# A transformer block on eight cores: experts of group 0 in one run, half of the probability transposes by DMA

## The edit

Group 0 now runs all of its eight experts before group 1 begins, and input tiles 4 to 6 are loaded behind the weights of experts 4 to 6, with tile 7 after tile 6. Tiles 8 to 11 have no `xt` step any more, so that they are transposed by DMA. In head pairs 4 to 7 of both attention turns the three `pt` steps become `ptd`: SyncE issues a DMA transpose of the block from `Pb` to `PT` once the exponentials are done. `Wo` is loaded in two halves, the second with the first residual tiles, the first in the third group.

```diff
@@ def head_pair(seg, hp, g):
     yield ("score", seg, hp, 0)
+    if not early:
+        yield ("ptd", seg, hp, 0)
...
-    if hp >= 1:
+    if 1 <= hp <= 4:
         yield ("pt", seg, hp - 1, 2)
     yield ("score", seg, hp, 1)
+    if not early:
+        yield ("ptd", seg, hp, 1)
...
-    yield ("pt", seg, hp, 0)
+    if early:
+        yield ("pt", seg, hp, 0)
     yield ("score", seg, hp, 2)
+    if not early:
+        yield ("ptd", seg, hp, 2)
...
-    yield ("pt", seg, hp, 1)
+    if early:
+        yield ("pt", seg, hp, 1)
@@ def attention(seg, g):
-        if seg == 0 and hp == 4:
-            yield ("w", "wo")
...
-    yield ("pt", seg, 7, 2)
@@ def first_groups():
-    yield ("w", "e23")
+    yield ("w", "e27")
     yield ("ugh", 0, "s1")
     yield ("uuh", 0, "s1")
     yield from unit(0, "s0")
     yield ("router", 0)
...
     yield from unit(0, 0)
+    yield ("gate", 0)
+    for e in range(1, 5):
+        yield from unit(0, e)
+    yield from ln(4)
+    yield from unit(0, 5)
+    yield from ln(5)
+    yield from unit(0, 6)
     yield ("xt", 4)
...
     yield ("xt", 5)
+    yield from ln(6)
+    yield ("ln_stat", 7)
+    yield from unit(0, 7)
+    yield ("ln_norm", 7)
+    yield ("w", "w3")
+    yield ("ugh", 1, "s0")
+    yield ("uuh", 1, "s0")
+    yield ("xt", 6)
+    yield ("xt", 7)
     yield ("gb", 0)
...
+    yield ("ugh", 1, "s1")
+    yield ("uuh", 1, "s1")
+    yield from unit(1, "s0")
+    yield from unit(1, "s1")
+    yield ("router", 1)
     yield ("w", "x8")
...
+    yield from unit(1, 0)
+    yield ("rank", 1)
+    yield from unit(1, 1)
+    yield ("gate", 1)
+    yield ("w", "res")
     yield ("hg", 0, 0)
...
@@ def third_group():
+        if e == 3:
+            yield ("w", "wo")
@@ sync
                 for n in range(8):
-                    if n == 4:
-                        sy.wait_ge(d_sh[0], 16)
-                    elif n == 5:
-                        sy.wait_ge(d_sh[1], 16)
-                    elif n == 6:
-                        sy.wait_ge(d_wgu[0], 16)
+                    if n in (4, 5, 6):
+                        sy.wait_ge(d_wgu[n], 16)
...
+                    elif st == "ptd":
+                        seg, hp, slot = at
+                        n = 8 * seg + hp
+                        k = 3 * n + slot
+                        _j0, _j1, p0, p1 = blocks(slot)
+                        sy.wait_ge(a_exp, exps_done(k))
+                        sy.wait_ge(p_av, 2 * (n - 1))
+                        sy.dma_start_transpose(
+                            out=PT[:, n % 2, p0:p1, :],
+                            in_=Pb[:, k % NPB, 0:p1 - p0, :].rearrange("p b k -> p (b k)")).then_inc(d_p[2 * slot + n % 2], 16)
@@ gpsimd
                         elif what == "res":
                             load_res(0)
                             load_res(1)
+
+                            gp.dma_start(out=Wo[:, 4:8], in_=dwo[4:8].rearrange("k p c -> p k c")).then_inc(d_wo, 16)
@@ tensor, av
+                        for slot in ((0,) if half == 0 else (1, 2)):
+                            t_.wait_ge(*(pt_free(n, slot) if hp < 4 else by_dma(n, slot)))
@@ scalar, score
-                        if k >= NPB:
-                            s.wait_ge(p_pt, k - NPB + 1)
+                        m = 8 * seg + hp - 1
+                        if m >= 0:
+                            s.wait_ge(*(by_dma(m, slot) if m % 8 >= 4 else (p_pt, 3 * place(m) + slot + 1)))
```

More of the change, by code:

```diff
@@ L219, in first_groups @@
     yield ("router", 0)
-    yield ("ln_stat", 4)
     yield from unit(0, "s1")
-    yield ("ln_norm", 4)
-    yield ("ln_stat", 5)
     yield ("rank", 0)
-    yield ("ln_norm", 5)
     yield from unit(0, 0)
+    yield ("gate", 0)
[5 more added lines that the diff above has]
+    yield from unit(0, 6)
     yield ("xt", 4)
-    yield ("gate", 0)
-    yield ("w", "e47")
-    yield from unit(0, 1)
     yield ("xt", 5)
-    yield ("gb", 0)
@@ L233, in first_groups @@
[L233 to L238, removed]
-    yield ("w", "x8")
-    yield from unit(0, 3)
-    yield ("xt", 7)
+    yield from ln(6)
[7 more added lines that the diff above has]
+    yield ("xt", 7)
+    yield ("gb", 0)
+    yield ("ugh", 1, "s1")
+    yield ("uuh", 1, "s1")
@@ L242, in first_groups @@
+    yield from unit(1, "s0")
+    yield from unit(1, "s1")
+    yield ("router", 1)
+    yield ("w", "x8")
+    yield from unit(1, 0)
[3 more added lines that the diff above has]
+    yield ("w", "res")
     yield ("hg", 0, 0)
-    yield from unit(0, 4)
-    yield ("router", 1)
     yield ("hg", 0, 1)
[L246 to L251, removed]
+    yield from unit(1, 2)
@@ L252, in first_groups @@
     yield ("gb", 1)
-    yield from unit(0, 5)
     yield ("hg", 0, 2)
[L255 to L260, removed]
-    yield from ln(9)
[L262 to L272, removed]
+    yield ("hg", 0, 3)
@@ L273, in first_groups @@
+    yield from ln(8)
+    yield from unit(1, 3)
+    yield from down(0)
+    yield from ln(9)
     yield from unit(1, 4)
     yield from down(1)
-    yield ("xt", 11)
+    yield from ln(10)
     yield from unit(1, 5)
-    yield ("hg", 1, 2)
[L278 to L282, removed]
+    yield ("hg", 1, 0)
+    yield from down(2)
+    yield from ln(11)
+    yield from unit(1, 6)
+    yield ("hg", 1, 1)
+    yield from down(3)
@@ L283, in first_groups @@
+    yield from ln(12)
+    yield from unit(1, 7)
+    yield ("hg", 1, 2)
     yield ("hg", 1, 3)
@@ L504, in exps_done, with place, by_dma, pt_free @@
             return 8 * (k // 3) + (4, 6, 8)[k % 3]
-        def pt_free(k):
-            return (a_pt, k // 3 + 1) if k % 3 == 2 else (v_pt, 2 * (k // 3) + k % 3 + 1)
+        def place(n):
+            return 4 * (n // 8) + n % 8
+        def by_dma(n, slot):
+            return d_p[2 * slot + n % 2], 16 * (2 * (n // 8) + (n % 8 - 4) // 2 + 1)
+        def pt_free(n, slot):
+            return (a_pt, place(n) + 1) if slot == 2 else (v_pt, 2 * place(n) + slot + 1)
         def x_of(n):
@@ L528, in build_nc @@
         d_g = [sem(f"d_g{i}") for i in range(2)]
+        d_p = [sem(f"d_p{i}") for i in range(6)]
         d_bias = sem("d_bias")
@@ L714, in _ @@
                             load_wgu(1)
[L715 to L719, removed]
+                        elif what == "e27":
+                            for e in range(2, 8):
                                 load_wgu(e)
@@ L739, in _ @@
                             gp.wait_ge(p_uu, U_NO[(1, 7)] + 1)
-                            gp.dma_start(out=Wo[:], in_=dwo.rearrange("k p c -> p k c")).then_inc(d_wo, 16)
+                            gp.dma_start(out=Wo[:, 0:4], in_=dwo[0:4].rearrange("k p c -> p k c")).then_inc(d_wo, 16)
                         elif what == "att1":
@@ L824, in _ @@
                         t_.wait_ge(d_sh[k], 16)
-                        t_.wait_ge(a_tr, 2)
+                        t_.wait_ge(a_tr, tr_copied(4 * g + 1))
                         bank_wait(b)
@@ L879, in _ @@
                                 if t == 0 and h == 0:
-                                    t_.wait_ge(d_wo, 16)
+                                    t_.wait_ge(d_wo, 32)
                                     t_.wait_ge(a_ot, 8 * SEG_OF[g] + 8)
@@ L944, in _ @@
                         ins.then_inc(p_pt, 1)
-                        free[b] = pt_free(k)
+                        free[b] = pt_free(k // 3, slot)
                     elif st == "av":
@@ L949, in _ @@
                         b = BANK[step]
+                        for slot in ((0,) if half == 0 else (1, 2)):
+                            t_.wait_ge(*(pt_free(n, slot) if hp < 4 else by_dma(n, slot)))
                         if half == 0:
-                            t_.wait_ge(v_pt, 2 * n + 1)
                             t_.wait_ge(a_v, 8 * seg + (4 if hp < 4 else 8))
@@ L954, in _ @@
                                 t_.wait_ge(g_one, 1)
-                        else:
-                            t_.wait_ge(v_pt, 2 * n + 2)
-                            t_.wait_ge(a_pt, n + 1)
                         bank_wait(b)
@@ L1126, in _ @@
                         _j0, _j1, p0, p1 = blocks(slot)
-                        v.wait_ge(p_pt, 3 * n + slot + 1)
+                        v.wait_ge(p_pt, 3 * place(n) + slot + 1)
                         if n == 0:
@@ L1224, in _ @@
                         _j0, _j1, p0, p1 = blocks(slot)
-                        s.wait_ge(p_pt, 3 * n + slot + 1)
+                        s.wait_ge(p_pt, 3 * place(n) + slot + 1)
                         if n == 0:
```

## The computation

```python
xn = layernorm(x)                                  # x: (4, 8192, 1024) f32
# attention on every 4th token: segments of 2048 tokens, 512 attended, 16 heads of 64, causal
q, k, v = split(xn[..., ::4] @ w_in.T + b_in)
att = softmax(mask(q @ k.T / 8)) @ v @ w_out.T + b_out      # zero for the other tokens
# two shared units and 8 routed experts of width 128, every expert computed for every token
w = softmax(xn @ wr), the 6 largest kept, divided by their sum
ffn = silu(xn @ ws1) * (xn @ ws2) @ ws3 + sum_e w[e] * (silu(xn @ w1[e]) * (xn @ w2[e])) @ w3[e]
out = x + att + ffn
```

## Where the time went without the edit

| | |
|---|---|
| median of 3 runs | 635.51 us (635.46 to 638.15) |
| profiled execution | 635.68 us, span of the slowest core 634.1 us |
| TensorE matmuls busy | 610.7 us (96%) |
| VectorE, ScalarE, GpSimd busy | 325.0, 178.4, 96.7 us |
| granted TensorE clock, mean of a core | 0.994 to 0.998 |
| DMA share, 0 to 20, 20 to 40, 40 to 60, 60 to 80 us | 0.94, 1.04, 1.04, 1.07 |
| DMA share, 286 to 324 and 510 to 550 us (late head pairs) | 0.24, 0.01 |

### One profiled run, no edit

One profiled execution on the slowest core, in us unless ns is written; L12 is line 12 of the kernel. 1 busy time (PEld: TensorE's weight loads), 2 busy tenths in 40 slices (PEclk: granted clock), 3 DMA queues, 4 the chain that ended last, 5 costly groups with the idle time before them and its releaser, 6 DMA issues.

```text
span 634.1 us, 11713 instructions; the slowest of 8 cores (631.0 to 634.1 us)
## 1 busy us (share of the span) xinstructions
PE 610.7 (96%) x3818; PEld 297.9 (47%) x3818; DVE 325.0 (51%) x637; ACT 178.4 (28%) x313; POOL 96.7 (15%) x170
## 2 busy tenths in 40 slices
PE   7879989999999999999999999999999999999995
PEld 3634444444445555555444444444555555444442
DVE  4573654453345664566745262634765465632332
ACT  2131221011135544554101100114455555201100
POOL 4140212311102212000122112201211000011001
PEclk9999999999999999999999999999999999999998
DMA  9999955899528999900197919904996200064014
GB/s 186 198 183 250 204 183 167 165 150 274 174 35 168 207 208 163 154 2 2 36 254 193 161 42 213 275 26 106 210 241 144 35 1 1 2 200 134 0 36 164
DMA packets 48553, 87.93 MB, mean 139 GB/s; under 512 B 23904, under 2 KB 24048, under 8 KB 47472
## 3 DMA queue, kind: packets, MB, share of 16 engines
q0 software_dynamic: 24560, 69.29, 49.3%
q1 hardware_dynamic: 23936, 17.90, 13.8%
HBM read 87.70 MB, written 16.84 MB: 165 GB/s over the span
## 4 chain that ended last, share of the span: by engine, by line
PE 77%; DMA 9%; DVE 6%; issue 3%; ACT 2%; POOL 1%; DVEq 0%; SPq 0%; POOLq 0%; ACTq 0%
PE PS L851 33%; PE PS L875 21%; PE PS L896 7%; PE PS L883 4%; PE PS L908 4%; DMA XF<-x 2%; DMA Wsh<-wsh 2%; PE PS L943 2%; PE PS L927 2%; DMA Vs<-gates 2%; DVE nmx L1120 2%; DMA Wv<-x 2%; PE PS L930 2%; ACT Pb L1217 1%; PE PS L963 1%
## 5 line engine op out<-in xcount | busy, mean ns | idle before, releaser
L851 PE MATMUL PS<-XN,Wgu 128*128 128x512 bf16 x896 | 198.9, 379 | 2.2 <-DMA Wgu<-wgu 2.2
L851 PEld LDWEIGHTS PS<-XN,Wgu 128*128 128x128 bf16 x896 | 86.5, 98 | 103.0 <-issue 2.8
L875 PE MATMUL PS<-W,HT 128*128 128x512 bf16 x448 | 105.8, 379 | 2.8 <-DVE HT L1085 2.8
L1176 ACT ACTIVATE sil<-PS 128x512 bf16<-128x512 f32 x62 | 36.9, 597 | 209.6 <-PE PS L851 194.9
L1217 ACT ACTIVATE Pb<-PS,nmx 128x128 bf16<-128x128 f32 (+3 forms) x128 | 58.7, 525 | 84.5 <-DVE nmx L1120 84.5
L1101 DVE TENSOR_TENSOR res<-PS,res 128x512 f32<-128x512 f32 x64 | 43.8, 691 | 73.7 <-PE PS L875 35.7
L875 PEld LDWEIGHTS PS<-W,HT 128*128 128x128 bf16 x448 | 42.9, 98 | 51.3 <-issue 3.4
L896 PE MATMUL PS<-XN,Wqk 128*128 128x512 bf16 x256 | 59.8, 379 | 0.0
L697 POOL TENSOR_TENSOR rs<-ve,mhalf 128x1 f32<-128x1 f32 x32 | 20.5, 639 | 214.1 <-DVE ve L995 214.1
L1120 DVE TENSOR_REDUCE nmx<-PS 128x2 f32<-128x256 f32 (+1 forms) x64 | 50.9, 817 | 3.5 <-PE PS L930 3.1
L765 POOL DMA_DIRECT2D out<-res x31 | 17.0, 549 | 213.9 <-DVE res L1101 213.9
(11 more groups left out here) (102 smaller groups left out, 555.6 us busy)
## 6 DMA issues: line engine op xcount, KB each, us to landing
res<-x POOLq DMA_DIRECT2D x32, 512.0 KB, 8.4
out<-res POOLq DMA_DIRECT2D x31, 512.0 KB, 5.2
XF<-x POOLq DMA_DIRECT2D x24, 512.0 KB, 11.2
Wqk<-wqk POOLq DMA_DIRECT2D x16, 512.0 KB, 8.0
G<-gates SPq DMA_DIRECT2D x7, 1024.0 KB, 10.8
Wgu<-wgu POOLq DMA_DIRECT2D x8, 512.0 KB, 15.6
Wv<-wv POOLq DMA_DIRECT2D x4, 1024.0 KB, 14.8
W<-w POOLq DMA_DIRECT2D x1, 2560.0 KB, 32.0
```

The costliest lines, as they stand in the source:

```text
L851: ins = t_.matmul(PS[:, b, t0:512], w[:, ci, c0:c0 + P], xn[:, ci, t0:512], start=(ci == 0), stop=(ci == CI - 1))
L875: ins = t_.matmul(PS[:, b, :], h_of(g, u)[:, P * t:P * (t + 1)], W3[:, k, cols], start=(k == 0), stop=(k == 9 and not attended))
L1176: s.activation(out=sil[:, i % NSIL, :], in_=PS[:, BANK[step], :], func=AF.Silu).then_inc(a_sil, 1)
```

## Timing with the edit

New time over old: 1.0113, so slower.

The changed kernel took 643.27 us (median of 4 runs, 642.52 to 644.09) against 635.49 us before: ratio 1.0113, 95% interval 1.0088 to 1.0139. It is slower by 7.8 us, where 625 us was predicted. (Medians here are of all runs and ratios of undisturbed runs alone; beside the several experiments the kernel before took 635.5 to 639.6 us, so these are compared by their ratios.)

A forecast was written before the change was run, and what follows sets the result against it. TensorE was taken to bound the kernel, busy for 610.7 of 634.1 us. 635.5 us, less 12.5 for probability transposes, plus 5 for new waits, less 3 at the start, gave 625 us, range 617 to 633 us.

The forecast's parts named there:

- Four tiles of group 2 are now transposed by DMA too, 1.8 us less of TensorE: At the start: transposes of four group 2 input tiles leave TensorE for DMA, saving 1.8 us of TensorE time.
- 10.4 us in the middle: Middle landing time of the before kernel's DMA transposes as large as the largest new one, mostly beside heavy transfers.
- A gain of 3 us for all of the start: At the start: shorter waits for Wgu and gated HT and fewer TensorE transposes, against later tiles, gain 3 us.
- tiles 4 to 7 and W3 come later: At the start: these input tiles and W3 arrive later, counted within the 3 us gain for the whole start.
- the DMA engines stay full until 80 us: At the start: the later tiles and W3 travel on DMA engines that are full until 80 us.
- 12.5 us less for the probabilities' transposes on TensorE: In attention: half of the 320 probability transposes leave TensorE, saving at most 12.8 us plus some idle time, counted as 12.5 us.
- 5 us of new waits at the ends of the turns: At each attention segment's end, TensorE waits 2 to 3 us for the DMA transpose, twice, say 5 us.
- nearly idle: In the late head pairs: the DMA engines have little traffic, so a new transpose lands in about 6 us.
- The price given for the slower side: Strongest way to a slower kernel: new transposes land after 10.4 us and the start loses time; 642 us, chance of slower 0.08.
- six waits of 1.5 us: In the slower case: six inner attention products each wait 1.5 us for probability transposes landing after 10.4 us.
- two of 7 us: In the slower case: two last attention products each wait 7 us for probability transposes landing after 10.4 us.
- 5 us at the start: In the slower case: the start loses 5 us to the late input tiles.

## Looking back

### Why the prediction was wrong

**The main cause.** The kernel is 7.8 us slower because TensorE now waits 7.5 to 12.1 us, by core, for four input tiles. The change takes the transposes of input tiles 8 to 11, those of group 2, off TensorE and, by its new order, has these tiles ready about 18 us later than before (tile 8 normalized at 88.9 us, against 71.0 us). A DMA transpose there lands up to 23 us after its issue, and the tile buffer holds two, so the first matmul of group 2 waits on every core, and the matmuls behind it then run in part at the lower clock (5.44 us for 16, against 3.62). Both halves are needed. With TensorE transposing these tiles in the new order the ratio to the kernel before fell from 1.0113 to 1.0005. In the kernel before, with these four transposes alone given to the DMA, it was 0.9996. With DMA and the new order of the experts, but tile 8 normalized at 71.5 us, it was 1.001, with at most 0.9 us of that wait left, though the transposes landed as late as 28.2 us after their issue. Of the 12.9 us lost between the first and the fifth output product, 8.8 went with the transposes back on TensorE (49.0 to 40.2 us); the other 4.1 stayed with the rest of the new order.

**"Four tiles of group 2 are now transposed by DMA too, 1.8 us less of TensorE": the step that failed.** The prediction booked these transposes as pure gain. It had the landing time, 10.4 us in the middle and 20.1 us at most, and used it for the attention alone. It did not work out when tiles 8 to 11 would be normalized and when TensorE needs them: on the profiled core the first transpose is issued at 89.8 us and TensorE is ready for group 2 at 114.7 us, 25 us for two rounds of landings.

**A gain of 3 us for all of the start, though tiles 4 to 7 and W3 come later: wrong by 14 us.** Up to the first output product the start did gain, 1.5 us in the median; the wait for the expert weights went. Between the first and the fifth output product it lost 12.9 us. Part of the lateness starts far ahead: GpSimd issues W3, the experts' output weights, and the inputs of tiles 8 and 9 behind the statistics of tile 7, which now come at 60 us, where the kernel before had issued both by 50 us. In between the DMA engines are mostly idle; on core 0 of the changed kernel, then of the kernel before:

```profile
50.00:60.00 10.00, 6.74 (x38) 3.53 (x37) 7.31 (x16) 2.64 (x3) 1.09 (x2) 0.83 0.37 125
```

```profile
50.00:60.00 10.00, 9.95 (x76) 4.63 (x76) 2.34 (x5) 1.19 (x2) 0.04 (x1) 1.00 1.01 303
```

The DMA share (last but one) is 0.37 against 1.01. The loads that were not made there are made between 60 and 110 us, under the transposes. That the DMA engines stay full until 80 us was read off the old order and didn't hold in the new one. That the late inputs cost by themselves shows with TensorE transposing: a wait of 4.3 us for tiles 8 and 10 stayed on the slowest core.

**12.5 us less for the probabilities' transposes on TensorE, 5 us of new waits at the ends of the turns: near in sum by luck, wrong in its parts.** The 160 transposes were 12.8 us of busy time, as predicted. They had overlapped with the matmuls beside them, so that on core 3 the busy time of the two turns fell by 9.0 us (255.0 to 246.0) and the turns by 8.1 us; the median core gained 6.6 us, against 7.5 forecast, since two errors cancel. The new waits at the ends of the turns didn't come: a transpose of the late pairs landed in 3.0 us in the median, not 6, and TensorE waits there for VectorE instead, 0.98 us on the profiled core. The landings taken from tiles that travel beside heavy loads were too long for quiet engines. They were not too long for pair 4 of the first turn. The prediction read "nearly idle" from 286 to 324 us, while pair 4's transposes are issued from 251 to 263 us on the profiled core, where the DMA share is 1.16 to 1.28; they landed after 14.0 to 19.9 us.

**What took part of even that: a longer end, and the slowest core.** Kept alone, with the start as before, the attention part gave a ratio of 0.9937, some 4 us, while the median core's turns were 6.5 us shorter. The prediction had no term for the end of the kernel: GpSimd's last DRAIN took 7.17 us on every core of all seven kernels that transpose probabilities by DMA, against 5.46 us in the kernel before, and the span ends right behind it, so 1.7 us are lost. In the kernel before with tiles 8 to 11 alone given to the DMA it took 5.5 us, so four more transposes do not lengthen it; whether the 24 others or their six new semaphores do wasn't tried. On some cores more goes where the first late transposes land late: in the run with the attention part alone three landed after 13.7 to 17.6 us on one core, TensorE waited 5.4 us for them, and that core's turns were no shorter than before; in the changed kernel the slowest core lost 3.0 us to landings of 14.0 to 19.9 us. In all seven kernels every landing above 6 us is one of the first four of the first turn. With eight cores the time is that of the unluckiest one. Which transfer holds such a transpose up wasn't tried.

**The price given for the slower side** was 642 us, near the 643.27 us measured, but by luck. Its own terms (12.5 us saved, six waits of 1.5 us, two of 7 us, 5 us at the start) add up to 651 us, not 642. And it came by another way: late transposes of the probabilities at the products that then did not wait, and 5 us for the late tiles, where the start lost 11.4 us in all. The chance of 0.08 was too low because the path from the tile loads to group 2 was never walked through.

**Rivals that fell.** The 1 MB broadcast of group 1's gates ahead of the transposes: moved behind them, tile 8's still landed after 20.1 us and the ratio was 1.0245. The earlier half of the attention's output weights: moved to the third group, the wait for the tiles stayed (4.4 to 21.2 us by core), at a ratio of 1.0218. On the cores that lost most in these two runs, tiles 10 and 11 landed after 18 to 19 us as well, where the changed kernel had 4 to 9 us; which loads do that, and how much each adds to a landing, stays open.

### What to carry to other kernels

When work goes from an engine to DMA, the engine's time saved is the small number. First write down when the data is ready, when its reader comes, how many transfers the buffers let run at once, and the landing time of the stretch where the transfer will run, not of a neighbouring one; here 1.8 us were saved, against a wait of 7.5 to 12.1 us. And when an order changes, walk through the issues behind it too: a load that an in-order queue issues behind some other engine's result moves with that result, and DMA engines that idle for 10 us early are missed later.

### What was not expected of the hardware

A DMA transpose takes more of the DMA engines than its bytes say. Counted packet by packet in the trace of the changed kernel, the 256-byte packets, nearly all of them of transposes, moved 11.6 MB on core 0, and by the time that they took this is 95.6 us of the 16 engines: 121 GB/s, and 110 to 135 GB/s on the eight cores. The loads and stores of the software queue moved 69.29 MB in 305.2 us: 227 GB/s, and 224 to 233 GB/s. In the quiet stretch of 280 to 300 us, where hardly anything but transposes travels, core 0 moved 46 and 48 GB/s at a share of 0.24 and 0.25, so some 190 GB/s for full engines. The Trainium skill, page "Advanced Engine Details and Errata", section "X-Bar Transpose (TRN2)", says that transpose DMAs are as fast as regular ones; in this case's traces they are not, at these sizes of 192 to 256 KB, and the measurement decides.

On full engines a tile's transpose of 256 KB landed up to 28.2 us after its issue. Those of the probabilities, of 192 and 256 KB, landed after 2.7 to 19.9 us on one core of one kernel, with a median of 3.0 us: a sevenfold spread.

The end of a program can grow with what stands in it: GpSimd's last DRAIN took 5.46 us in the kernel before and 7.17 us in every kernel with the probability transposes by DMA, on all eight cores.

TensorE's clock fell with two of its waits: after the 10.8 us of waiting on core 0 the next 16 matmuls took 5.44 us, not 3.62, and after 3.3 us of waiting at 54 us the next 16 took 4.84. On core 0 the granted clock of 125 to 131 us was 0.65 in the mean, and on core 1 that of 120 to 140 us was 0.79, a part at the lower of the two levels of 1.2 and 2.4 GHz. The wait of 10.8 us thus cost 12.6. The wait of 3.0 us in the late pairs, at 274 to 277 us, left the clock at 1.00.
